# Four gather passes of a graph network wait for the block that a step group needs, by a counter of landed groups

### What is the reference?

```python
# layer 0: an MLP on each edge, mean over the target's edges
h = jnp.concatenate([x[row], edge_attr], axis=1)
h = jax.nn.elu(h @ W1a + b1a) @ W1b + b1b
agg = _segment_mean(h, col, x.shape[0])
...
# layer 1: two attention convolutions (gat1, gat2)
...
# layer 2: three sage convolutions (sage0, sage1, sage2)
agg = jax.ops.segment_sum(h[edge_src], edge_dst, num_segments=n)
return h @ Ws + (agg * inv_deg) @ Wn + b
...
# layer 3: softmax over the target's edges, weighted sum, MLP (pool)
```

### Which lines change?

Whoever issues the waits on the gather's own semaphores now counts the landed groups into one semaphore, `blocks_landed`, four blocks at a time and in order: GpSimd itself in mlp (before the last gather of the next group), ScalarE in the sage passes (before it makes the one-hot matrices of the group 8 further on). TensorE reads the number of the last block that its step group needs and waits until the counter has passed it; in mlp it does so before the last of the group's four products, and VectorE's own wait goes.

```diff
+LANDED_BEFORE = {k: G * NBG * n for n, k in enumerate(RING_GROUPS)}
+COLLECT = 8
...
+        def blocks_needed(eng_type, k, g):
+
+            at = g * G + G - 1
+            last = nc.values_load_multi_w_load_instructions(
+                block_i[0:1, at:at + 1], engines=(eng_type,), min_val=0, max_val=NB - 1,
...
+            return (last & 511) + (LANDED_BEFORE[k] + 1)
...
+                def report(j):
+                    pool.wait_ge(ring_filled[j % n], RING_COUNT[k, j])
+                    pool.sem_inc(blocks_landed, G)
+
                 for j in range(NBG):
                     if j >= n:
                         pool.wait_ge(freed, at + j - n + lag)
                     for block in range(j * G, min((j + 1) * G, NB)):
+                        if k == "mlp" and j and block == min((j + 1) * G, NB) - 1:
+                            report(j - 1)
...
+                if k == "mlp":
+                    report(NBG - 1)
...
                 pe.wait_ge(ea_loaded[g % 2], 16 * G * (g // 2 + 1))
+                needed = blocks_needed(mybir.EngineType.PE, "mlp", g)
                 for j in range(G):
+                    if j == G - 1:
+                        pe.wait_ge(blocks_landed, needed)
                     mm = pe.matmul(pre(g % 2)[:, j, :], ea_sb[:, g % 2, j, :], weight("W1a", 1), start=True, stop=True)
...
-                    blocks = min(g, NBG - 1)
-                    pe.wait_ge(ring_filled[blocks % RING_GROUPS[k]], RING_COUNT[k, blocks])
+                    pe.wait_ge(blocks_landed, blocks_needed(mybir.EngineType.PE, k, g))
...
             def mark_pass(k):
+
+                def report(j):
+                    act.wait_ge(ring_filled[j % RING_GROUPS[k]], RING_COUNT[k, j])
+                    act.sem_inc(blocks_landed, G)
+
                 for g in range(NG):
...
+                    if 0 <= g - COLLECT < NBG:
+                        report(g - COLLECT)
                     mark_nodes_of(k, g)
+                for j in range(NG - COLLECT, NBG):
+                    report(j)
...
-                blocks = min(g, NBG - 1)
                 dve.wait_ge(edge_product, g + 1)
-                dve.wait_ge(ring_filled[blocks % RING_GROUPS["mlp"]], RING_COUNT["mlp", blocks])
```

More of the change, by code:

```diff
@@ L111 @@
 RING_COUNT = ring_counts()
+LANDED_BEFORE = {k: G * NBG * n for n, k in enumerate(RING_GROUPS)}
+COLLECT = 8
+assert LAG <= COLLECT
 def program(nc, edges_i, src_blocks, ea_blocks, ea_rows, x_rows, xT_in, wpack, rpack, out):
@@ L344, in program @@
         slots_ready, sums_read = sem("slots_ready"), sem("sums_read")
+        blocks_landed = sem("blocks_landed")
         ring_filled = [sem(f"ring_filled{q}") for q in range(max(RING_GROUPS.values()))]
@@ L402, in slots @@
                 slot(g, g % ways, *tiles(g, 1)[0])
+        def blocks_needed(eng_type, k, g):
+            at = g * G + G - 1
+            last = nc.values_load_multi_w_load_instructions(
+                block_i[0:1, at:at + 1], engines=(eng_type,), min_val=0, max_val=NB - 1,
+                skip_runtime_bounds_check_because="the merge path, counted on the chip, stays in the grid")[1][0]
+            return (last & 511) + (LANDED_BEFORE[k] + 1)
         def half(g, b):
@@ L1195, in mark_pass @@
             def mark_pass(k):
+                def report(j):
+                    act.wait_ge(ring_filled[j % RING_GROUPS[k]], RING_COUNT[k, j])
+                    act.sem_inc(blocks_landed, G)
+                assert COLLECT < len(onehots_of(k))
                 for g in range(NG):
```

### Where does the old version spend its time?

One profiled execution on the slowest core, in us unless ns is written; L12 is line 12 of the kernel. 1 busy time (PEld: TensorE's weight loads), 2 busy tenths in 40 slices (PEclk: granted clock), 3 DMA queues, 4 the chain that ended last, 5 costly groups with the idle time before them and its releaser, 6 DMA issues.

```text
span 5100.0 us, 45469 instructions
## 1 busy us (share of the span) xinstructions
PE 2447.7 (48%) x10308; PEld 1925.2 (38%) x10308; DVE 2158.7 (42%) x5041; ACT 1817.7 (36%) x4227; POOL 2656.3 (52%) x2793
## 2 busy tenths in 40 slices
PE   4766677043335033334344455444545444355555
PEld 3555554033335033334223343333433333244444
DVE  3666674044447034447222231233313333455557
ACT  1665565032324122323433334333133332243333
POOL 3455530655550755551566635666346565466661
PEclk7888898555555555555566567776765555677777
DMA  4344430232331322220355433333146666344441
GB/s 145 106 121 115 119 100 22 62 63 61 65 65 25 71 57 62 60 62 21 102 143 139 135 100 104 95 92 91 50 115 175 168 170 184 98 123 126 126 121 47
DMA packets 589254, 497.71 MB, mean 98 GB/s; under 512 B 73835, under 2 KB 530592, under 8 KB 588656
## 3 DMA queue, kind: packets, MB, share of 16 engines
q1 hardware_dynamic: 484630, 254.57, 18.0%
q0 software_dynamic: 101696, 235.14, 17.9%
q10 hardware_dynamic: 2684, 5.18, 0.3%
HBM read 426.04 MB, written 68.57 MB: 97 GB/s over the span
## 4 chain that ended last, share of the span: by engine, by line
another core or an unknown queue 28%; DVE 24%; issue 17%; PE 14%; POOL 6%; DVEq 4%; DMA 2%; ACT 2%; SPq 1%; ACTq 0%
DVE big L1347 6%; POOL big L591 6%; PE ps L737 3%; DVE ps L1805 2%; DMA big<-in_ea_blocks 2%; DVE y_and_h L1611 2%; PE ps L990 2%; PE ps L849 1%; DVEq L1347 1%; PE ps L746 1%; PE ps L901 1%; PE ps L674 1%; DVEq L415 1%; DVE big L1759 1%
## 5 line engine op out<-in xcount | busy, mean ns | idle before, releaser
L591 POOL DMA_INDIRECT big<-table_sage,src_block x1173 | 1107.3, 944 | 891.2 <-issue 335.7
L604 POOL DMA_INDIRECT big<-table_gat,src_idx x832 | 786.7, 946 | 810.0 <-DVE y_and_h L1613 290.7
L1347 DVE TENSOR_TENSOR big<-big,ps 128x257 f32 (+3 forms) x1664 | 593.1, 356 | 348.5 <-remote 123.9
L591 POOL DMA_INDIRECT big<-table_mlp,src_block x391 | 369.9, 946 | 351.9 <-DVE ps L1367 192.7
L618 POOL DMA_INDIRECT y_and_h<-table_pool,src_block x391 | 391.7, 1002 | 285.3 <-issue 115.4
L1135 ACT ACTIVATE rows<-iota,dst_rel 128x128 f32<-128x128 f32 x768 | 243.3, 387 | 436.6 <-remote 324.0
L737 PE MATMUL ps<-w_sb,ea_sb 128*128 128x256 f32 x832 | 258.7, 465 | 215.5 <-issue 104.9
L1347 DVE TENSOR_TENSOR y_and_h<-y_and_h,ps 128x256 f32 x416 | 175.1, 421 | 426.2 <-remote 242.0
L925 PE MATMUL ps<-border_rows,ident_b 98*128 98x512 bf16 x196 | 115.3, 588 | 468.5 <-issue 171.0
L990 PE MATMUL ps<-big,y_and_h 128*128 x624 | 205.3, 486 | 228.2 <-DVE big L1852 172.3
L1759 DVE TENSOR_TENSOR_SCAN big<-ps,big 128x512 f32<-128x512 f32 x98 | 125.4, 1280 | 397.1 <-remote 273.9
(11 more groups left out here) (298 smaller groups left out, 5489.3 us busy)
## 6 DMA issues: line engine op xcount, KB each, us to landing
big<-in_ea_blocks SPq DMA_DIRECT2D x194, 256.0 KB
ea_sb<-in_ea_blocks SPq DMA_DIRECT2D x416, 64.0 KB
ea_sb<-rel_rows SPq DMA_DIRECT2D x208, 128.0 KB
prefix_blocks<-big SPq DMA_DIRECT2D x97, 256.0 KB
big<-prefix_blocks SPq DMA_DIRECT2D x97, 256.0 KB
below_blocks<-big SPq DMA_DIRECT2D x97, 256.0 KB
rows<-in_ea_rows SPq DMA_DIRECT2D x97, 256.0 KB
big<-table_sage,src_block POOLq DMA_INDIRECT x1173
```

Of the source, the lines that this page charges most:

```text
L591: pool.indirect_dma_start(ring[:, (block + RING_FIRST[k]) % (n * G), :], None, table[k], bass.IndirectOffsetOnAxis(src_block[:, block:bloc ...
L604: pool.indirect_dma_start(ring[:, step % GAT_RING, :], None, table[k], bass.IndirectOffsetOnAxis(src_idx[:, step:step + 1], 0))\
L1347: dve.tensor_tensor(to, to, bank_of(j), ALU.add).then_inc(accumulated, 1)
```

### What were the times without the change?

| | |
|---|---|
| median of three runs | 5101.87 us (5100.11 to 5108.52) |
| profiled execution, its own time | 5101.77 us |
| its span | 5100.0 us |
| TensorE busy | 2447.7 us (48%) |
| VectorE busy | 2158.7 us (42%) |
| ScalarE busy | 1817.7 us (36%) |
| GpSimd busy | 2656.3 us (52%) |
| gathers of sage0, sage1, sage2 | 1173, first at 2436.6 us, last at 4317.5 us |
| gathers of mlp | 391, first at 38.8 us, last at 722.3 us |

### What happened to the run time?

The kernel now needs 0.64% more time.

The changed kernel took 5135.28 us (median of 10 runs) against 5103.17 us before (10 runs): a ratio of 1.0064, with a 95% interval of 1.0047 to 1.0082. It is slower by about 32 us. One of the ten took 6126 us at a granted clock of 0.50 and is left out of the ratio. The profiled execution of the changed kernel took 5120.57 us, one of its shortest, so the trace holds only 18.7 us of the loss (span 5118.7 us against 5100.0 us).

The account below looks back on a forecast made before the run. Gathers were taken to pace the sage passes. 55 us from fewer stops plus 20 us of tails made 75 us, less 10 to 20 us for reads: about 60 us won, 5048 us, 8 times in 10 between 4980 and 5110.

Parts of the forecast that it names:

- A looser wait would spare GpSimd a fifth of its 278 us of stops: Sage passes: steps running up to six groups ahead leave stalled engines more in hand before the ring is full; 55 us won.
- After the last gather one to three step groups would remain instead of nine: Ends of the sage passes: a shorter tail wins 10 us in sage1 and some 5 us in each other pass.
- Mlp would gain nothing and lose 10 to 20 us by the read: Mlp: GpSimd waits 193 us for VectorE's sums, so looser waits win nothing; TensorE's block-number reads cost 10 to 20 us.
- The 0.19 us: Mlp before the change: the time the prediction said VectorE already waits for TensorE's products.
- The prediction's 0.1 to 0.2 us a group: Mlp: estimated cost of TensorE's block-number read for each of 104 groups, 10 to 20 us in all.
- GpSimd's wait in mlp for the group before would fall into its idle time: Mlp: GpSimd's own wait for the group before falls into its idle time; no cost was counted for it.
- Reads and reports in the sage passes "may eat" some of the gain: TensorE's added reads and ScalarE's in-order reports, stalling along with VectorE, may eat some of the 60 us; no size given.
- The strongest way to slower: Mlp: GpSimd's report waits too long, reads cost 0.7 us a group; over 100 us lost, 5150 us; any slower outcome 0.19.

### Why was the prediction wrong?

The main cause of the outcome, 32 us slower, is what TensorE does on its path to learn the block number: one read and the arithmetic on it per step group. With the numbers written in as constants and all else as in the change, the ratio falls from 1.0064 to 1.0013. Point by point:

- **A looser wait would spare GpSimd a fifth of its 278 us of stops, 55 us. This step failed.** The stops were 276 us after the change. With constants, so at no price for reading, a wait for the needed block beat a wait for the step group's own number by 6 us of 5120 (ratios 1.0013 and 1.0025, intervals overlapping). What TensorE waited for already said so in the kernel before. In sage0 and sage2 none of its idle time (2500:3060 and 3750:4310) ended with a gather; VectorE ended 180 and 158 us of it, mostly with the sum behind its scan; here sage2 (idle us, times, longest):

```profile
PE ps L925 <- DVE big L1809: 93.9, 25, 21.0
PE ps L925 <- issue: 73.0, 32, 7.3
PE ps L925 <- DVE y_and_h L1795: 61.4, 6, 11.1
```

Only in sage1 did 67.8 us of it end with a gather, and 187.4 us with VectorE. There GpSimd gathers on while TensorE's count of finished step groups stands, until no place is free. The changed kernel in sage1, in the timeline:

```profile
3602.91 2.04 PE L921 MATMUL ps<-big,rows 128*128 x4 [0.20 <-issue]
...
3607.36 0.94 POOL L610 DMA_INDIRECT big<-table_sage,src_block  x1 [0.30 <-issue]
3612.00 1.28 ACT L1158 ACTIVATE s_run<-iota,dst_rel 128x128 f32<-128x128 f32 x4 [9.78 <-remote]
3612.11 2.11 DVE L1380 TENSOR_TENSOR y_and_h<-y_and_h,ps 128x256 f32 x4 [15.52 <-remote]
3612.24 0.95 POOL L610 DMA_INDIRECT big<-table_sage,src_block  x1 [3.93 <-remote]
...
3614.47 2.07 PE L921 MATMUL ps<-big,rows 128*128 x4 [9.51 <-DVE y_and_h L1380]
```

VectorE has stood for 15.5 us, ScalarE for 9.8 us; both go on 3.7 us after the last gather has ended. The same follows the gathers that end at 3579.6 and 3637.0 us, and before the change the one that ends at 3623.6 us, where both go on 4.3 us later. "remote" hides that all three engines wait for one semaphore, `summed`, which TensorE raises behind the last product of a step group: VectorE before it adds, ScalarE before it writes over a one-hot matrix, GpSimd before it writes over a place in the ring. TensorE's products are recorded as ended at 3604.95 us, but the trace has the next two counts only at 3611.98 and 3612.10 us. TensorE itself then waits for VectorE's sums, since in sage1 it runs at most four step groups ahead of them. The place of a block group is freed by the step group five behind, and the change left that as it was. So a step that may start earlier wins little in sage1 too: when the gathers stop, what is missing is the count of steps whose products are made, and not a block.

The Trainium skill, page "SBUF — State Buffer", section "Who interferes with whom", has VectorE and GpSimd share one pair of ports and ScalarE wait for nobody at its own. The trace gives no sign of a wait for a port here: ScalarE stood along with VectorE, and all three engines went on behind TensorE's count, within 0.24 us of each other. Why the count comes late no run shows.

- **After the last gather one to three step groups would remain instead of nine, 20 us in the three passes. This failed with the first step.** In sage1 VectorE had eleven groups left when the last gather had been issued and ended 29 us after it, against ten groups and 24 us before, and 25 us with constants (the last gather ended at 3645.6 us there, VectorE's sums at 3671.0 us). With the reads VectorE had waited 6.4 us for TensorE's products just then.

- **Mlp would gain nothing and lose 10 to 20 us by the read. Right, size and place.** (The 0.19 us that it took for VectorE's wait for the products stands in its row as "issue", a wait for nothing that the profile shows; for the products VectorE waited 61.1 us in the whole pass before and 83.8 us after.) The pass lengthened by 12.7 us, the change in mlp alone cost 13 us (1.0027), and moving the read ahead of TensorE's wait for VectorE took all of it away (1.0000). TensorE started 0.40 us after VectorE's result instead of 0.06 us. The prediction's 0.1 to 0.2 us a group holds for the mean, 12.7 us over 104 groups being 0.12 us, as many groups have slack to hide it.

- **GpSimd's wait in mlp for the group before would fall into its idle time. Right.** With constants for the reads and the reports left in, the pass took 654.2 us, before 654.1 us.

- **Reads and reports in the sage passes "may eat" some of the gain. Undersized: it was the other half of the loss.** The change in the sage passes alone cost 0.29%, about 15 us. At the end of sage2 a group of products started every 2.5 us with reads and every 2.1 us with constants at the same clock. Against the kernel with constants in every pass, whose mlp pass was as long as before and which cost 0.13%, that puts some 8 us on the reads in the sage passes and leaves some 7 us for counting the groups through ScalarE. This split is arithmetic on ratios whose intervals are 0.1% either way, and was not tried on its own.

The strongest way to slower, in which GpSimd's reports stall mlp and the read costs 0.7 us a group, gave 5150 us. That is near the measured time, but by another way: the reports did not stall mlp, and the read cost it 0.12 us a group in the mean.

The Trainium skill, page "DMA: Bandwidth & Descriptors", section "Latency and other measured facts", puts the floor of a tensor load at about 600 ns. TensorE's reads of a block number in mlp took less here, 295 to 489 ns with a median of 300 ns, and 0.34 us reached the path (0.40 less 0.06).

### What carries over to other kernels?

Before loosening a wait, look at what ends the stall behind it: gathers that stop because the count that frees the ring comes late win nothing from data that may be used sooner. A value that the chip must read to know what to wait for belongs ahead of the wait in front of it, so that it returns while the engine is idle: in mlp that one move took 13 us away. That isn't always enough: in the sage passes the read stood ahead of the waits for blocks and one-hot matrices from the start, and by the arithmetic above it still cost some 8 us. And when a change has a gain and a price, run it once with the price at zero (constants in place of the reads): two such kernels, one with the looser wait and one without, showed that the gain was no more than about 6 us. Count in the trace, too, that what was added to a kernel has run: a read whose result nothing used never did.

### What did the runs show of the hardware?

- TensorE's counts of finished step groups came late and together while GpSimd issued an indirect gather every 1.25 us. In sage1 of the kernel before, products recorded as ended by 3619.3 us were followed by three counts between 3627.90 and 3628.09 us, 2.8 us after the last gather had landed (3625.1 us). VectorE, ScalarE and GpSimd waited for them. VectorE's waits that the profile calls "remote" in the stretch 3120:3650 of the kernel before, 237 us, are waits for this semaphore. Why the counts come late is open.
- A read of one number from SBUF by TensorE took 300 ns at the median in mlp (104 reads, 295 to 489 ns). With it in front of the products they started 0.34 us later.
- With such reads in each step group, TensorE's register operations, reads and waits in sage1 took 0.5 us or more in 206 cases and 215 us in all, against 56 us before. The cause is open.
- The mean gather took 944 ns in the kernel before and in two of the experiments (the change in the sage passes alone, and the read moved ahead in mlp), and 946 to 947 ns in the changed kernel and the rest. It doesn't follow the reports in mlp, which kernels of both groups have; no run shows what it follows.
